# Agent attention with an MLP and a filtered residual: the MLP's two products interleaved in halves

## What was changed

The products run in the order: first product 0 to 3, output 0 to 3, first product 4 to 7, output 4 to 7. The first product stays in banks 4 to 7 and the output in banks 0 to 3. The leftover rows of M get a buffer of their own, in the slot of F's low half that has been moved away; GpSimd clears it once the moves of F have landed, ahead of its borders. The statistics and the padding of the first channel pair come during the second half.

```diff
+        left_m = f_all_lo[:, FULL, :]
 # SyncE
-                sp.wait_ge(left_clear, b + 1)
-                move_left(f_hi, f_lo, f_left)
+                sp.wait_ge(left_clear, 2 * b + 1)
+                move_left(left, f_hi, f_lo, f_left)
...
+                sp.wait_ge(left_clear, 2 * b + 2)
+                move_left(left_m, m_hi, m_lo, m_left)
                 sp.wait_ge(h1_made, 8 * b + 8)
-                move_left(m_hi, m_lo, m_left)
 # GpSimd
                 pool.memset(left.bitcast(F32), 0.0).then_inc(left_clear, 1)
+                for moved in f_moved:
+                    pool.wait_ge(moved, 32 * (b + 1))
+                pool.wait_ge(f_left, 48 * (b + 1))
+                carry(pool, 0)
+                pool.memset(left_m.bitcast(F32), 0.0).then_inc(left_clear, 1)
                 border(0)
                 border(1)
 # VectorE
-                for i in range(8):
-                    h1_again(i)
...
+                for i in range(4):
+                    h1_again(i)
+                for i in range(4):
+                    x2_add(i)
+                    if i:
+                        x2_stats(i - 1)
+                link(x2_stats(3), carried=False)
+                channel_stats(range(2), stat1_ready)
+                for i in range(4, 8):
+                    h1_again(i)
+                group_norm(gstat1_ready, 2 * b, 3, 1, range(2), norm1_ready)
...
+                for n in range(PADS):
+                    pad(1, n)
+                for i in range(4, NT):
...
+                    x2_add(i)
+                    if 4 < i < NT - 1:
+                        x2_stats(i - 1)
 # TensorE
-                h1_full_tiles(0)
-                for i in range(8):
-                    if i == 0:
-
-                        h1_full_tiles(1)
-                    elif i > 1:
-                        h1_full_tiles(i)
-                    h1_left(i)
...
+                def out_tile(i):
+
                     if i % 4 == 0:
                         pe.wait_ge(h1_low, 8 * b + i + 4)
                         pe.wait_ge(h1_ready, 8 * b + i + 4)
-                    bank = psum[:, (4 + i) % 8, :]
+                    bank = psum[:, i % 4, :]
...
+                def h1_half(half):
+
+                    h1_full_tiles(4 * half)
+                    for i in range(4 * half, 4 * half + 4):
+                        if i % 4:
+                            h1_full_tiles(i)
+                        h1_left(i)
+                        if i == 5:
+                            pe.wait_ge(x2_ready, NT * b + 4)
+                            group_stats(2 * b, 3, range(2), stat1_ready, gstat1_ready)
+
+                h1_half(0)
+                for i in range(4):
+                    out_tile(i)
+                h1_half(1)
+                for i in range(4, NT):
+                    out_tile(i)
```

More of the change, by code:

```diff
@@ L535, in move_under, with move_left @@
                         .then_inc(moved, 16)
-                def move_left(high, low, moved):
+                def move_left(to, high, low, moved):
                     for k, src in enumerate((low, high, high)):
-                        sp.dma_start(left[32 * k:32 * k + LEFT, :].bitcast(F32), src[FULL * UNDER:PAIR, FULL, :].bitcast(F32))\
+                        sp.dma_start(to[32 * k:32 * k + LEFT, :].bitcast(F32), src[FULL * UNDER:PAIR, FULL, :].bitcast(F32))\
                             .then_inc(moved, 16)
@@ L966, in image @@
                     act.wait_ge(h1_made, 8 * b + i + 1)
-                    act.activation(h1_hi[:, f, HALF * nh:HALF * nh + HALF], psum[:, (4 + i) % 8, :], ACT.Relu,
+                    act.activation(h1_hi[:, f, HALF * nh:HALF * nh + HALF], psum[:, 4 + i % 4, :], ACT.Relu,
                                    bias=b1p[:, f:f + 1]).then_inc(h1_ready, 1)
@@ L1411, in h1_again @@
                         dve.wait_ge(h1_low, 8 * b + i - 1)
-                    dve.tensor_scalar(h1_tmp[:, i % 2, :], psum[:, (4 + i) % 8, :], b1p[:, i % 4:i % 4 + 1], 0.0,
+                    dve.tensor_scalar(h1_tmp[:, i % 2, :], psum[:, 4 + i % 4, :], b1p[:, i % 4:i % 4 + 1], 0.0,
                                       ALU.add, ALU.max).then_inc(h1_full, 1)
@@ L1434, in win_rest, with x2_add, x2_stats @@
                                       win_hi[0:WIN_N, s % 2, :].bitcast(F32), ALU.subtract).then_inc(win_low, 1)
-                for i in range(NT):
+                def x2_add(i):
+                    t, cs = i // 2, slice(HALF * (i % 2), HALF * (i % 2) + HALF)
+                    dve.wait_ge(o_made, NT * b + i + 1)
+                    dve.tensor_tensor(x2[:, t, cs], psum[:, i % 4, :], xin[:, t, cs], ALU.add).then_inc(x2_ready, 1)
+                def x2_stats(i):
+                    dve.wait_ge(x2_ready, NT * b + i + 1)
+                    return bn_stats(x2, i // 2, i % 2)
+                for i in range(4):
[9 more added lines that the diff above has]
+                group_norm(gstat1_ready, 2 * b, 3, 1, range(2), norm1_ready)
+                dve.wait_ge(norm1_ready, 2 * b + 1)
+                dve.wait_ge(border_ready, CT * b + 2)
+                for n in range(PADS):
+                    pad(1, n)
+                for i in range(4, NT):
                     if i == NT - 1:
@@ L1802, in h1_full_tiles @@
                         pe.wait_ge(f_low, 4 * b + 4)
-                    if i == 4:
-                        pe.wait_ge(m_low, 3 * b + 3)
+                    if i >= 4:
+                        pe.wait_ge(h1_ready, 8 * b + i - 3)
+                        pe.wait_ge(h1_low, 8 * b + i - 3)
                     ns, fs = slice(4 * (i // 4), 4 * (i // 4) + 4), slice(P * (i % 4), P * (i % 4) + P)
@@ L1809, in h1_full_tiles @@
                             pe.wait_ge(f_moved[t], 32 * (b + 1))
-                        mm3(psum[:, (4 + i) % 8, :], f_all_hi[:, t, fs], f_all_lo[:, t, fs], qT_hi[:, ns, t, :], qT_lo[:, ns, t, :],
+                        mm3(psum[:, 4 + i % 4, :], f_all_hi[:, t, fs], f_all_lo[:, t, fs], qT_hi[:, ns, t, :], qT_lo[:, ns, t, :],
                             t == 0, False)
@@ L1817, in h1_left @@
                     ns, fs = slice(4 * (i // 4), 4 * (i // 4) + 4), slice(P * (i % 4), P * (i % 4) + P)
-                    mm(psum[:, (4 + i) % 8, :], left[0:LEFT_ROWS, fs], qT_hi[0:LEFT_ROWS, ns, FULL, :], False, True)\
+                    mm(psum[:, 4 + i % 4, :], left[0:LEFT_ROWS, fs], qT_hi[0:LEFT_ROWS, ns, FULL, :], False, True)\
                         .then_inc(h1_made, 1)
-                h1_full_tiles(0)
-                for i in range(8):
-                    if i == 0:
-                        h1_full_tiles(1)
-                    elif i > 1:
-                        h1_full_tiles(i)
-                    h1_left(i)
                 def cut(s):
@@ L1847, in image @@
                         pe.wait_ge(h1_ready, 8 * b + i + 4)
-                    bank = psum[:, (4 + i) % 8, :]
+                    bank = psum[:, i % 4, :]
                     if i == 0:
+                        pe.wait_ge(m_low, 3 * b + 3)
                         pe.wait_ge(m_moved, 16 * (2 * FULL) * (b + 1))
+                    if i >= 4:
+                        pe.wait_ge(x2_ready, NT * b + i - 3)
+                    if i == NT - 1:
+                        pe.wait_ge(gs_read[1], 2 * b + 1)
                     for t in range(FULL):
@@ L1864, in image @@
                         pe.wait_ge(m_left, 16 * 3 * (b + 1))
[L1865 to L1868, removed]
+                    mm(bank, qT_hi[0:LEFT_ROWS, i, FULL, :], left_m[0:LEFT_ROWS, :], False, True).then_inc(o_made, 1)
+                def h1_half(half):
[13 more added lines that the diff above has]
+                    out_tile(i)
                 def up(s):
```

## The computation

```python
# per image: C = 512 channels, N = 1024 tokens, 8 heads, 49 agents; layer 0
xn = group_norm(x)
a = conv(adaptive_pool(xn, 7))                     # agents
agg = softmax(a @ k.T * scale) @ v                 # k, v from xn @ kv_w.T
q_attn = softmax(q @ a.T * scale)                  # q from xn @ q_w.T
x_out = (q_attn @ agg) @ proj_w.T + proj_b
x = x + relu(x_out @ enh1_w.T + enh1_b) @ enh2_w.T + enh2_b + x_out
# layer 1: x + down_filter(clip(leaky_relu(up_filter(group_norm(x)) + bias)))
```

## Where the time went without the edit

| what | value |
|---|---|
| median of 3 runs | 577.39 us (575.83 to 584.6) |
| the profiled execution, slowest core | 573.9 us (cores: 562.0 to 573.9) |
| PE, matmul busy | 507.3 us, 88% |
| DVE (VectorE) busy | 364.9 us, 64% |
| ACT (ScalarE) busy | 253.2 us, 44% |
| POOL (GpSimd) busy | 223.2 us, 39% |
| chain that ended last | PE 59%, DVE 20%, DMA 10% |
| granted TensorE clock, 173.2 to 215.4 us | 1.00 |

### Its profile

One profiled execution on the slowest core, in us unless ns is written; L12 is line 12 of the kernel. 1 busy time (PEld: TensorE's weight loads), 2 busy tenths in 40 slices (PEclk: granted clock), 3 DMA queues, 4 the chain that ended last, 5 costly groups with the idle time before them and its releaser, 6 DMA issues.

```text
span 573.9 us, 7958 instructions; the slowest of 8 cores (562.0 to 573.9 us)
## 1 busy us (share of the span) xinstructions
PE 507.3 (88%) x2954; PEld 439.1 (77%) x2954; DVE 364.9 (64%) x764; ACT 253.2 (44%) x447; POOL 223.2 (39%) x297
## 2 busy tenths in 40 slices
PE   0097979888899999788998999988999999999996
PEld 0054779877488887676998999977678888999996
DVE  3744348895532379989874657898432267576874
ACT  0310433283330036576683743364421026897673
POOL 4311064565251005554463405468242004774041
PEclk9996998999999999989997999999999999999998
DMA  6814552000100113001060110000110000010102
GB/s 163 193 46 153 139 183 73 2 0 22 35 21 32 47 37 111 2 1 38 5 194 0 52 39 1 0 2 1 42 35 5 1 1 1 2 38 0 38 1 75
DMA packets 21811, 26.23 MB, mean 46 GB/s; under 512 B 10280, under 2 KB 11032, under 8 KB 21772
## 3 DMA queue, kind: packets, MB, share of 16 engines
q1 hardware_dynamic: 12796, 17.29, 10.0%
q10 hardware_dynamic: 8976, 8.42, 5.4%
HBM read 19.14 MB, written 4.90 MB: 42 GB/s over the span
## 4 chain that ended last, share of the span: by engine, by line
PE 59%; DVE 20%; DMA 10%; ACT 2%; ACTq 2%; POOL 2%; issue 2%; SPq 1%; DVEq 0%; POOLq 0%
PE psum L1564 53%; PE psum L1839 5%; DMA reg_a<-in_w2T 3%; DMA reg_a<-in_w1T 3%; ACTq L843 2%; DVE reg_f_r L1433 2%; DMA x<-filter_scratch 2%; DVE reg_y L1476 2%; DVE reg_y L1119 2%; DVE reg_f_r L415 1%; DVE reg_a_r L1353 1%; DVE reg_a L1292 1%; DVE reg_y L1276 1%; DMA agent_scratch<-reg_m 1%; DVE reg_m_r L1353 1%
## 5 line engine op out<-in xcount | busy, mean ns | idle before, releaser
L797 POOL TENSOR_TENSOR reg_y<-reg_y 128x512 f32<-128x512 f32 x58 | 75.5, 1303 | 87.3 <-ACT reg_y L996 87.3
L1433 DVE TENSOR_TENSOR reg_f_r<-psum,reg_f_r 117x512 fp32r<-117x512 f32 x90 | 61.7, 687 | 45.7 <-ACT reg_f_r L814 45.4
L1564 PEld LDWEIGHTS psum<-op_dn,reg_y 128*128 128x128 f32 x512 | 67.7, 194 | 11.3 <-DVE reg_y L1476 6.2
L814 ACT ACTIVATE reg_f_r<-psum 117x512 fp32r<-117x512 f32 x90 | 53.6, 598 | 43.5 <-PE psum L1839 43.5
L1564 PE MATMUL psum<-op_dn,reg_y 128*128 128x117 f32 (+5 forms) x512 | 68.2, 276 | 3.1 <-DVE reg_y L1476 3.1
L1564 PE MATMUL psum<-reg_a_r,reg_f_r 128*128 128x392 f32 x264 | 64.7, 345 | 4.2 <-DVE reg_a_r L1353 2.8
L1564 PE MATMUL psum<-reg_f_r,op_up 119*128 119x512 f32 x192 | 61.5, 429 | 4.0 <-DVE reg_f_r L1433 3.9
L996 ACT ACTIVATE reg_y<-psum 128x512 f32<-128x512 f32 x90 | 53.6, 595 | 9.9 <-PE psum L1564 7.6
L1839 PE MATMUL psum<-ident,reg_a 128*117 128x128 f32 x360 | 56.8, 282 | 0.2
L1564 PEld LDWEIGHTS psum<-reg_a_r,reg_f_r 128*128 128x128 f32 x264 | 48.0, 189 | 5.7 <-issue 4.4
L1839 PEld LDWEIGHTS psum<-ident,reg_a 128*117 128x117 f32 x360 | 46.3, 185 | 1.6 <-DVE x L1448 1.0
(11 more groups left out here) (202 smaller groups left out, 1075.8 us busy)
## 6 DMA issues: line engine op xcount, KB each, us to landing
xin<-in_x SPq DMA_DIRECT2D x8, 512.0 KB, 5.1
reg_a<-in_x_turned SPq DMA_DIRECT2D x4, 1024.0 KB, 9.3
out<-x SPq DMA_DIRECT2D x16, 256.0 KB
reg_a<-in_proj ACTq DMA_DIRECT2D x1, 1024.0 KB, 10.0
reg_a<-in_w1T ACTq DMA_DIRECT2D x1, 1024.0 KB, 14.5
reg_y<-in_pwT ACTq DMA_DIRECT2D x1, 1024.0 KB, 17.3
w_k<-in_wk ACTq DMA_DIRECT2D x1, 1024.0 KB, 9.6
w_q<-in_wq ACTq DMA_DIRECT2D x1, 1024.0 KB, 13.6
```

Source lines behind the costliest of these rows:

```text
L797: pool.tensor_tensor(y, y, up_fifth[:, s % 2, :], ALU.add).then_inc(y_sum, 1)
L814: return act.activation(out_, in_, ACT.Copy, scale=scale)
L1433: dve.tensor_tensor(win_lo[0:WIN_N, s % 2, :], psum[0:WIN_N, 4 + s % 2, :], win_hi[0:WIN_N, s % 2, :].bitcast(F32), ALU.subtract).then_inc ...
L1564: return pe.matmul(out_, lhsT, rhs, start=start, stop=stop, **kw)
```

## Measured

The kernel now needs 3.7% more time.

The kernel takes 598.26 us after the change (596.23 to 599.55, 4 runs) and 577.01 us before it (4 runs): a ratio of 1.0373, with a 95% interval of 1.034 to 1.0406. It is slower by 21.25 us. The ratio leaves out one of the four executions before, 584.6 us, which was in a slower state of the chip.

What follows compares the result with a forecast made beforehand. The prediction took TensorE's unbroken matmul chain, from the second image's projections to the last output tile, as the bound; 577.4 + 12.4 (four handovers) + 3 (leftover rows) = 592.8, less overlap: 592 us, range 585 to 597.

Steps and rivals of the forecast that it cites:

- The direction: Whole kernel: slower by over 2% given chance 0.78, within 2% 0.20, faster by over 2% 0.02.
- Four waits of about 3.1 us: Output tiles 0 and 4, both images: TensorE idles about 3.1 us for a just-finished tile's low part, 12.4 us in all.
- The matmuls behind a wait cost what they did before the change: TensorE after each handover: unstated; the forecast said no matmul is removed or added and priced only idle time.
- the sum of 577.4 + 12.4 + 3: Whole kernel: starting time plus four handovers plus leftover-row waits, 592.8 us, less a little for overlap: 592 us.
- 1 to 2 us per image of waiting for the leftover rows of F: Output tile 0: leftover rows are needed right after its own nine matmuls; 1 to 2 us per image, 3 us in all.
- GpSimd's later clearing of its borders and VectorE's statistics stay off the path: Beside TensorE's products: GpSimd's backlog is gone by tile 3, and VectorE's statistics finish before TensorE asks; no time added.
- The strongest way to no slowdown: VectorE-bound stage behind the first image: VectorE work done during handovers gives back most of 15 us, about 580 us; within 2%: 0.20.

## Afterwards

### Why the prediction was wrong

It forecast 592 us with 585 to 597 as the range; 598.26 us was measured. The direction and the waits themselves were right, and the sum was too small, since it put nothing for the clock that falls after a wait: 15 us forecast, 21.25 us measured.

**The main cause** is that in the order of halves an output tile follows directly on the first-product tile whose low part it waits for, four times in the two images, so that TensorE stands idle and loses 3.06 us each time, and that the idle time then makes TensorE's clock fall to half, which costs 1.8 us more on the mean. With the wait put off to the matmuls that read those tiles, in the same order of halves, the kernel took 580.75 us, some 3 us over the kernel before.

The terms can be read from the timelines of all eight cores, from one execution of each kernel, as the time from the first matmul of the first product to the start of the last addition to the residual. For the slowest core before, that is 476.72 - 415.36 = 61.36 us in the second image. Means over eight cores, us:

| kernel | first image | second image |
|---|---|---|
| before | 62.20 | 61.36 |
| before, with one such wait per image put in | 66.73 | 64.72 |
| halves, wait put off | 63.03 | 62.69 |
| halves, wait filled with useless matmuls | 70.05 | 69.05 |
| after (halves, wait idle) | 72.03 | 72.89 |

In the second image the steps are 1.33 us for all that is left with the wait put off (the wait for the leftover rows is most of it), 6.36 us for two waits and 3.84 us for the clock, 11.53 us together; in the first image 0.83, 7.02 and 1.98 us, 9.83 us together. The sum of 21.36 us agrees with the measured 21.25 us. The 1.98 us is low: in the kernel with useless matmuls two cores were at half clock at the start of the first image's stretch already, ahead of any wait, and took 71.5 us where the others took 69.4 to 69.8.

- *Four waits of about 3.1 us, read before the change as the time that ReLU, repeat and subtraction take behind the last matmul of a first-product tile.* Right: start to start it was 3.29 to 3.30 us, 3.06 us above the pitch, at every handover.
- *The matmuls behind a wait cost what they did before the change.* This step failed. It was never said; the sum of 577.4 + 12.4 + 3 priced a wait at its idle time and put nothing for what comes behind it. Behind the waits most of some 3.7 us was granted at 1.2 GHz (0.57 and 0.55 in two such stretches) and the nine next matmuls took 3.0 to 4.0 us for 2.10 at 30 of 32 handovers. By the table the clock cost 1.98 + 3.84 = 5.8 us; counted over the thirty matmuls behind each wait it is 1.8 us a wait, some 7 us in all. Filling the waits with useless matmuls kept the clock behind them at 1.00 and gave 593.28 us, 15.4 us over the kernel before, which is about what was forecast, with the waits as long as they were. The kernel before had no idle time inside this stretch once its first tile was under way, so its granted clock of 1.00 there could not show the price.

  The Trainium skill, "TensorE: Matmul & The Clock Gate", section "HAM oscillation — how this bites in real kernels", describes a loop that waits for data between short batches of matmuls, so that each batch begins cold, which is at the lower clock. The trace agrees: here three or four batches in an execution of a core begin so, at a pitch of 0.43 us for 0.23.
- *1 to 2 us per image of waiting for the leftover rows of F, the first product's weight, 3 us in all.* Right for the second image: TensorE stood idle for them for 0.96 to 1.10 us on all eight cores. Too much for the first, where only four cores did, and the whole step is 0.83 us: there the kernel before already waited for other moves of F, 1.6 us on its slowest core.
- *GpSimd's later clearing of its borders and VectorE's statistics stay off the path.* Right as far as the runs tell: with the wait put off they are all still there and the kernel is some 3 us over before.
- *The strongest way to no slowdown, a gain in the VectorE-bound stage behind the first image.* It did not come. From the last residual addition of the first image to the first matmul of the second image's first product, the eight cores' mean is 196.6 us before and 196.4 us after.

What stays open: why the clock fell at 30 of 32 handovers of the changed kernel, but at 7 of 16 when one wait of the same length per image was put into the kernel before. At the first wait of an execution it fell on six of eight cores in both kernels; at the later ones it fell 24 times in 24 in the changed kernel and once in eight in the other. No run tells why. Of the 3 us left with the wait put off, the two images' stages account for 2.2 us; the rest is within the interval of that ratio (1.6 to 4.7 us).

### What to carry to other kernels

When a reorder makes TensorE wait, price the wait as its idle time plus a stretch of the matmuls behind it at half clock, and call the second term possible rather than sure; in this kernel a wait of 3.1 us cost 1.4 to 2.9 us more where the clock fell, and next to nothing where it did not. When halves are interleaved, put the wait for the newest tile at the matmul that reads that tile, and let the accumulation group begin with terms that are long ready: that edit alone took back 18 of 21 us here.

### What the runs showed of the hardware that was not expected

An idle time of about 3.1 us was enough for the granted clock to fall to 1.2 GHz behind it, but not always: with the same gap it fell at 30 of 32 handovers of the changed kernel and at 7 of 16 of the kernel before with one wait per image put in. The fall did not come at one point of the gap: on the slowest core the granted clock still reads 1.00 in the idle stretches from 164.0 to 166.8 and from 437.2 to 440.0, while on core 0 it reads 0.90 in one from 199.8 to 203.0. How long the half clock lasted differed too: at eight of the 30 falls the matmuls were still slow well behind the ninth. A gap of about 1 us (0.97 us, the wait for the leftover rows on the slowest core) was followed by a pitch of 0.23 us.
